# A graph layer and a gated feed-forward layer in one kernel: where VectorE adds x to the y rows

### What is the reference?

```python
n = layernorm(x)
mean = segment_sum(n[dst], src) / maximum(count, 1)   # per target row
x1 = x + n @ W1.T + b1 + mean @ W2.T + b2
n1 = layernorm(x1)
shared = mlp3(n1, sW*, sb*)                           # 256 -> 256 -> 128 -> 256
gates = softmax(n1 @ gW + gb); top 2 of 4, softmax over those two
gated = sum(weight_e * expert_e(n1))                  # 4 experts, 256 -> 128 -> 64 -> 256
out = x1 + shared + gated
```

### What was edited?

In DVE's step, the wait for x1n of the group before and the call of `base_rows` move from between the first and second low part of h2 to between the fourth and fifth low part of layer 1. The loop over the six low parts is cut in two for that.

```diff
                 if back:
-                    for t in range(H1T):
+                    for t in range(H1T - 2):
+                        h1_low(t)
+                if front:
+                    if g.c:
+                        dve.wait_ge(S["x1n_ready"], g.n(NS))
+                    base_rows(dve, g)
+                if back:
+                    for t in range(H1T - 2, H1T):
                         h1_low(t)
...
                     gated(0)
                     gated(1)
                     h2_low(0)
-                if front:
-                    if g.c:
-                        dve.wait_ge(S["x1n_ready"], g.n(NS))
-                    base_rows(dve, g)
                 if back:
                     h2_low(1)
                     h2_low(2)
```

### What did one profiled run look like?

How to read it: one execution, slowest core, us unless ns; L and a number is a source line. 1 busy time by engine, 2 the same in 40 slices (tenths; PEclk the granted TensorE clock), 3 DMA queues, 4 the chain that set the end, 5 groups by cost and what they waited for, 6 DMA issues and landing times.

```text
span 3130.8 us, 60711 instructions
## 1 busy us (share of the span) xinstructions
PE 2946.4 (94%) x19417; PEld 2649.8 (85%) x19417; DVE 2442.7 (78%) x7756; ACT 2101.2 (67%) x3807; POOL 1689.6 (54%) x1554
## 2 busy tenths in 40 slices
PE   7999999999779999999999999999999999999998
PEld 7999999999768888888888888888888878888887
DVE  6776776775268888888888888888888887888886
ACT  4665666666457676767676777777676766767775
POOL 1477777778665555454454545454554554554540
PEclk9999999999889999999999999999999999999999
DMA  8787787787554444444444444444444444444441
GB/s 254 223 243 222 220 233 223 221 234 203 137 136 123 118 123 117 123 118 123 118 123 116 123 117 123 121 123 123 126 120 121 123 105 114 123 117 124 116 115 49
DMA packets 271848, 456.82 MB, mean 146 GB/s; under 512 B 146598, under 2 KB 176687, under 8 KB 271526
## 3 DMA queue, kind: packets, MB, share of 16 engines
q1 hardware_dynamic: 203926, 295.51, 36.1%
q10 hardware_dynamic: 30800, 102.42, 10.0%
q0 software_dynamic: 36800, 54.95, 7.4%
HBM read 302.24 MB, written 164.30 MB: 149 GB/s over the span
## 4 chain that ended last, share of the span: by engine, by line
DVE 31%; ACT 13%; issue 11%; DMA 7%; PE 6%; SPq 3%; POOL 0%; DVEq 0%; POOLq 0%
ACT h1f L1324 7%; DMA gbc<-gate_d 5%; DVE x_sb L1473 5%; DVE h_lo L1512 4%; DVE y_sb L1448 4%; DVE l_st L1482 4%; ACT x1n_sb L1382 3%; PE acc L1244 3%; DVE x_sb L1517 2%; DVE h2f L1507 2%; PE acc L1296 2%; SPq L1597 2%; DMA gate_d<-wst_T 2%; ACT h_hi L1347 2%; DVE h_lo L1500 1%
## 5 line engine op out<-in xcount | busy, mean ns | idle before, releaser
L170 POOL DMA_INDIRECT rows<-z_d,tab x500 | 537.8, 1076 | 710.3 <-DVE e_lo L1442 562.4
L1244 PE MATMUL acc<-x1T_hi,wl_hl 128*128 128x500 f32 x2400 | 658.6, 390 | 7.3 <-ACT h1f L1324 7.3
L182 POOL TENSOR_SCALAR e_oh<-iota_sb,tab 128x250 fp32r<-128x250 f32 (+1 forms) x500 | 480.8, 972 | 325.5 <-PE acc L1227 319.3
L810 PE MATMUL acc<-w_hl,xT_hi 128*125 128x256 f32 x3200 | 578.2, 284 | 6.9 <-issue 4.9
L1500 DVE TENSOR_TENSOR h_lo<-h1f,h_hi 128x500 fp32r<-128x500 f32 x600 | 398.3, 677 | 213.3 <-ACT h_hi L1331 148.4
L423 POOL DMA_INDIRECT tab_d<-pair,idx x400 | 481.3, 1203 | 134.6 <-issue 131.9
L1244 PEld LDWEIGHTS acc<-x1T_hi,wl_hl 128*128 128x128 f32 x2400 | 445.0, 188 | 91.9 <-ACT h1f L1324 7.7
L1296 PE MATMUL acc<-wl_hl,h_hi 128*125 128x256 f32 x2400 | 489.3, 284 | 0.0
L810 PEld LDWEIGHTS acc<-w_hl,xT_hi 128*125 128x125 f32 x3200 | 466.4, 188 | 14.4 <-issue 13.3
L1324 ACT ACTIVATE h1f<-acc,bl_sb 128x500 f32<-128x500 f32 x600 | 403.4, 672 | 4.3 <-PE acc L1244 3.1
L1296 PEld LDWEIGHTS acc<-wl_hl,h_hi 128*125 128x125 f32 x2400 | 397.5, 188 | 0.0
(11 more groups left out here) (152 smaller groups left out, 6187.2 us busy)
## 6 DMA issues: line engine op xcount, KB each, us to landing
gbc<-gate_d SPq DMA_DIRECT2D x400, 125.0 KB
xs<-in_x SPq DMA_DIRECT2D x100, 448.0 KB
z_d<-zs ACTq DMA_DIRECT2D x100, 448.0 KB
y_d<-ys ACTq DMA_DIRECT2D x100, 448.0 KB
y_sb<-y_d SPq DMA_DIRECT2D x100, 448.0 KB
x_sb<-in_x SPq DMA_DIRECT2D x100, 448.0 KB
out<-x_sb SPq DMA_DIRECT2D x100, 448.0 KB
e_oh<-code_d SPq DMA_DIRECT2D x25, 488.3 KB
```

The source lines that it names most:

```text
L170: pool.indirect_dma_start(out=rows[g.h][:, q, :], out_offset=None, in_=z_d, in_offset=bass.IndirectOffsetOnAxis(ap=tab[g.h][:, q, 0:1], ax ...
L182: pool.tensor_scalar(e_oh[:, q, w], iota_sb[:, w], tab[g.h][:, q, 1:2].bitcast(F32), None, ALU.is_equal).then_inc(S["e_oh_ready"], 1)
L810: mm = pe.matmul(o, (xT_hi, xT_lo)[a][:, g % 2, f, cols_], w12_hl[:, w, f, wt], start=b == 4 and n == 0, stop=n == 5)
L1244: mm = pe.matmul(bank[L1_BANKS[t]][:, 0:GN], wl1_hl[:, w, f, t * P:(t + 1) * P], (x1T_hi, x1T_lo)[a][:, f, :], start=n == 0, stop=n == 5)
```

### How long did it take before?

| | |
|---|---|
| device time, median of 3 runs | 3121.8 us (3115.1 to 3123.36) |
| the profiled execution's own time | 3132.32 us |
| its span, first to last instruction | 3130.8 us |
| busy: PE, PEld | 2946.4 us (94%), 2649.8 us (85%) |
| busy: DVE, ACT, POOL | 2442.7 us (78%), 2101.2 us (67%), 1689.6 us (54%) |
| DMA | 456.82 MB, 146 GB/s over the span |
| chain that ended last, by engine | DVE 31%, ACT 13%, issue 11%, DMA 7%, PE 6% |

### What was expected?

PE, busy 94%, bounds it; its 89.4 us of waits at L1292 for h2's low parts are the ceiling. 47.1 us plus 3 make 50, off the median 3121.8: about 3072, range 3060 to 3098.

### Did it help?

Faster: a run takes 1.6% less time than it did.

The changed kernel takes 3071.6 us (median of 8 runs, 3063.3 to 3080.1) against 3123.4 us for the kernel before (10 runs beside it). The ratio is 0.9837, with a 95% interval of 0.9818 to 0.9856. The difference is 51.8 us, 1.7%. In two later groups of runs, with the kernel before beside it each time, the same change gave 0.9809 [0.9772, 0.9847] and 0.9815 [0.9784, 0.9846]. The profiled execution took 3074.3 us at a granted clock of 0.989, where that of before took 3132.3 us at 0.988. Of these 58 us, 62 are won in the main pass, 1.2 are lost ahead of it and 2.7 behind it. (The profiled execution of before was 9 us above the median of its kernel, so 58 is more than the medians' 51.8.) A full step, from the start of layer 1 to the next such start, takes 21.77 us on the average where it took 22.41 (98 steps each, from the timeline).

A forecast was written before the change was run, and what follows sets the result against it.

The forecast's parts named there:

- The old place: DVE, low parts of h2: without the add the third starts 0.03 us after ACT's cast, gaining 47.1 us over 98 steps.
- a wait at L1448 itself: Sign of being wrong: the moved add on DVE would itself wait for its inputs; the forecast expected them always there.
- The new place costs nothing: DVE, layer 1: two 0.54 us waits before the fifth and sixth low parts swallow the add, 0.11 us to spare.
- the 13 us that the range kept for a long one: Allowance in the bounds should the add run long in each step, up to 0.13 us behind the sixth low part.
- the gating's waits should stay as they are: Sign expected in the changed profile: DVE's waits at the gating unchanged; a grown gating wait would be wrong.
- 3 us for the third low part itself: DVE, third low part of h2: 0.76 us in 60 steps against 0.67 to 0.68; worth 0 to 5 us, 3 taken.
- The sum: Whole kernel: 47.1 us plus 3 make 50 us off the median of 3121.8, giving about 3072, or 1.6%; 77%.
- Rival 1: Third low part of h2 waits for POOL's first e_oh: gain only 10 to 24 us, 3098 to 3112; 11%.
- Rival 2: Gates' arrival at the gating does not move with the transpose: only 19 steps gain, 7 us, 3115; 5%.
- Rival 3: POOL's gathers hold the add in the new place: 10 to 20 us slower, 3132 to 3142; 4%.
- Rival 4: PE's whole wait before layer 3 goes, more than forecast: 3121.8 − 89 = 3032; 3%.

The follow-up runs named there:

- Two adds: Changed kernel with the add done twice in the new place, the first result unused: 3123.6 us, 0.9991 of the kernel before.
- the small add: Changed kernel with the add in the new place cut from 125x1024 to 125x4: 3078.0 us, 0.9855 of the kernel before.
- the pause on POOL: Kernel before with an unused POOL comparison between the second and third gather of each group: 3147.9 us, 0.9949 of the kernel before.
- the useless add: Kernel before with a second, unused add between the fourth and fifth low part of layer 1, real add unmoved: 3149.4 us, 0.9915.
- the add before the gating: Changed kernel with the add put behind the x1T low parts, right before the first gating: 3154.9 us, 1.0093 of the kernel before.
- without gates in the new order: Changed kernel with the gating multiplying by ones and not waiting for the gates' transfer: 3084.4 us, 0.9767 of the kernel before.
- the late output: Changed kernel with the second half of the output add moved behind the gates' rank and weights: 3099.6 us, 0.9805; repeated, 3098.6 us, 0.9767.
- the early add: Changed kernel with the add one place earlier, between the third and fourth low part of layer 1: 3096.4 us, 0.9764 of the kernel before.

### Why the prediction came out, and where it missed

**The old place: as forecast.** The term of 47.1 us (98 steps, DVE 0.03 us behind ACT's cast, the 0.36 to 0.54 us of lateness gone) came out at 47 us. Every mark of it is in the profile: L1512 on ACT in 100 steps and 53.9 us, the third low part 0.03 us after its cast, L1292 at 33.2 us (25.0 and 23.0 in the two other profiles of the change) where 40 were forecast, L1500 down by 106 us where 95 were. One sign of being wrong that the prediction names did turn up, a wait at L1448 itself: 0.5 us, once, for x1n, in the second lead-in step.

**"The new place costs nothing": right as a cost, missed as an effect.** Two adds show the cover, the small add that no more is to be had from it. The add took 1.218 to 1.258 us over the run, so the 13 us that the range kept for a long one were not needed. But the step said that nothing behind or beside the new place would change, and it did. The third gather is held for 0.74 us by the wide add, and this is worth something: the second relu of h2 is late in no step, the first gating starts 12.38 us into the step on the average instead of 12.47 (12.28 and 12.25 in the two other profiles), and the gating waits 42.6 us instead of 52.8. The sentence "the gating's waits should stay as they are" is wrong. Alone, this effect is worth 17 us in the kernel before (interval 11 to 22) by the pause on POOL and 22 us by the useless add (interval 17 to 36).

**"3 us for the third low part itself": missed.** Its mean length is 0.727 us before and 0.729 after. It isn't only the old place that stretched it; its length goes with where POOL's one-hots stand. In the changed kernel it was 0.71 us at most in the 29 steps in which it starts ahead of the first one-hot, up to 0.82 where it starts within 0.2 us behind it, and 0.86 to 0.94 in 12 steps, all of them 0.7 us or more behind it. In the run with the add before the gating nearly every step is of this last kind; without gates in the new order the low part comes ahead of the one-hots in 97 steps and takes 0.68 in all.

**The sum.** Forecast 50 us, measured 51.8. The total is nearer than its terms, and that is luck: 3 us that did not come and 4 lost outside the main pass stand against some 15 that were not seen (the 9 of the second gating and the 6 behind the low part), and the profiled pair lies some 6 us further apart than the medians. The removal alone, as the small add gives it, is 45 us (interval 29 to 61), the delay of the gathers alone 17, and both together 52 to 58. As far as the intervals go the parts add up; how much of the second survives once the first is there, only the 13 us between the small add and the change tell, in four runs of each.

**The rivals.** Rival 1, a third low part held for the length of a one-hot, does not come: in the step shown POOL, starting 0.05 us ahead, and DVE run side by side, and over the 98 steps the low part takes 0.729 us, some 5 us together above 0.68, where the rival loses 0.27 us in each, 26 us. A weaker form of it is there in the 12 long steps named above. The rule by which it was made (the Trainium skill, SBUF — State Buffer, section Who interferes with whom: with two SBUF inputs on DVE and SBUF reads on GpSimd, the instruction that starts second is blocked until the other has finished) agrees with these traces in that both engines get longer, and not in how much: where DVE came second it lost 0.26 us, in the middle of a row of one-hots, and did not wait out the one-hot that it met: that ended at 1929.21 + 0.91 = 1930.12, after which a whole low part would have ended at 1930.80, and it ended at 1929.27 + 0.94 = 1930.21. Rival 2, a fixed arrival of the gates, falls: with the late output the transpose ends 0.59 us earlier in the step (2.83 us into it instead of 3.42), and the first gating starts 0.25 to 0.42 us earlier (11.96 and 12.00 us instead of 12.25 to 12.38). Rival 3 had the two engines the wrong way round: the gather doesn't hold the add, the add holds the gather (1.22 us as ever for the one, 1.74 for the other), and later gathers made the kernel faster. Rival 4 did not come, for the reason given with it: ACT's cast is the next limit, at 53.9 us of DVE's wait. Where the gating starts earlier within the step, as with the late output, most of PE's wait goes too (10.8 us left).

**What stays open.** Why PE's release reaches ACT's second relu a microsecond late in some 8 of 98 steps, and why a later third gather ends that, no run tells; the link rests on which of eleven kernels have such steps and on the two interventions above, not on a mechanism. Nor do they tell what wins the 6 us behind the low part. That the gating comes sooner because the gathers' transfers have moved out of the way of the gates is a guess that no run tests. The packet records fit it only in part: while the gates' 256 packets of 2000 bytes run, 115 packets of the gathers' queue do in the kernel before and 95 to 99 in the three profiles of the change, but the last of the 256 ends 11.26 us into the step before and 11.28, 11.19 and 11.13 after.

**A version that beats both.** The add one low part earlier (0.9764 of before) and the late second output (0.9767) stand against 0.9815 for the change on the same chip: 17 and 15 us less. Their intervals overlap that of the change by 0.001, but the runs themselves do not: the six of the change take 3112.2 us or more, those of the two versions 3107.2 or less. On this chip they beat it. For the late output the second group, without the change beside it, gave only 0.9805 [0.9776, 0.9834], so the size of its gain is less sure than one group makes it look. The two were not combined.

### What carries over to other kernels?

In this kernel, taking an instruction out from between a producer and a critical wait was worth not its own length but the distance to the next late input: 0.51 us of a 1.22 us add in the step shown, read from the cast that ended 0.54 us ahead. Look for the new place by adding up the waits on both sides and test it by putting the moved work there twice. And count what the moved instruction does to the engines beside it: a change on DVE shifted POOL's DMA issues, and they were part of the result though nothing in the order of POOL had changed.

### What did the runs show of the hardware?

A DVE tensor_tensor of 125x1024 from SBUF holds a POOL gather that is being issued: 1.74 to 1.83 us instead of 1.00, in the rows shown of the kernel after and of the early add (1.72 us on the average with the useless one), and not with an add of 125x4 (1.00 us on the average). The Trainium skill (SBUF — State Buffer, section Who interferes with whom) tells of a probe in which a tensor_tensor did not stall a DMA, and infers that it leaves descriptor generation alone; in these runs the gather is held, and whether by the reading of its indices from SBUF or by the making of descriptors, they don't separate. This kernel became faster when a transfer was delayed that is hardly waited for (ACT's waits for gathered rows are two in the kernel before and one with the pause, 14.0 and 14.7 us): the pause of 0.71 us on POOL made 3165.4 us into 3147.9.
